# A graph layer with routed experts: router, ranking and dispatch in one pipeline, expert rows added to x in DRAM by scatter

## The edit

Router, ranking and dispatch become one block, together with the experts. The code is written out tile by tile, without loops, up to the experts. In one step DVE does the sums of tile t - 2, the scaling of tile t - 3 and the bias of tile t - 6; after every seventh tile it ranks those seven (`route`, 34 instructions on 56 columns) and adds their counts to running counts (`base`). Every expert has a region of fixed size in `xs`, so that a batch's places are known without the later ones, and POOL scatters a batch while the next is worked on. A row in `xs` has four more columns: the two weights, the first expert's number and the node's number. The second normalisation comes from the first one's variance, without statistics of its own. SP stores x + attention + mixing to `acc`, and the weights of the first two experts are loaded at the start.

The experts multiply their rows by the weight and POOL adds them to `acc` in DRAM by scatter with `compute_op=ALU.add`, one tile after the other. `ys` and the combine are gone; at the end one transfer copies `acc` to `out`. Rows that pad an expert's last tile are written as zeros (`tmpl`) and carry node numbers past the last node. The zero fills are gone.

```diff
-    xs = nc.dram_tensor("xs", [(FMAX + 2) * FT, C], F32).ap()
-    ys = nc.dram_tensor("ys", [FMAX * FT, C], F32).ap()
+    xs = nc.dram_tensor("xs", [X * XCAP * FT, XW], F32).ap()
+    acc = nc.dram_tensor("acc", [NP + 2 * P, C], F32).ap()
...
-                        sp.dma_start(xs.rearrange("(r p) c -> p r c", p=P), bc(zero[:, 0:C], 1, (FMAX + 2) * FT // P)).then_inc(st_zero, 16)
-                        sp.dma_start(ys.rearrange("(r p) c -> p r c", p=P), bc(zero[:, 0:C], 1, FMAX * FT // P)).then_inc(st_zero, 16)
...
                 @block.sync
                 def _(sp):
...
+                    for e in range(2):
+                        sp.dma_start(fw1[:, e, :, :], w1[e].rearrange("(o p) f -> p o f", p=P)).then_inc(ld_w[e], 16)
+                        sp.dma_start(fw2[:, e, :, :], w2[e].rearrange("(m p) c -> p m c", p=P)).then_inc(ld_w[e], 16)
+                    for t in range(NT):
+                        if t + QR < NT:
+                            load(t + QR)
+                        sp.wait_ge(x2_ready, t + 1)
+                        sp.dma_start(acc[t * P:t * P + P, :], xm[:, t, :]).then_inc(st_x2, 16)
...
+                    after(sp, y_sent, total + 1)
+                    sp.sem_inc(passed, 1)
+                    sp.dma_start(out.rearrange("(a b) c -> a (b c)", a=125),
+                                 acc[0:N, :].rearrange("(a b) c -> a (b c)", a=125)).then_inc(st_out, 16)
...
                 @block.gpsimd
                 def _(pool):
+                    def fetch(t):
+                        after(pool, a_used, t - AR + 1)
+                        pool.indirect_dma_start(arow[:, t % AR, :], None, aggs, bass.IndirectOffsetOnAxis(
+                            ap=place_i[:, t:t + 1], axis=0)).then_inc(ld_a[t % AR], 16)
+
+                    for t in range(2 * RB):
+                        fetch(t)
+                    for i in range(NB):
+                        pool.wait_ge(place_ready, i + 1)
+                        for j in range(RB):
+                            s = (RB * i + j) % (2 * RB)
+                            for k in range(2):
+                                pool.indirect_dma_start(xs, bass.IndirectOffsetOnAxis(ap=pstage[:, i % 2, k, j:j + 1], axis=0),
+                                                        xstage[:, s, :], None).then_inc(st_x[s], 16)
+                            if (i + 2) * RB + j < NT:
+                                fetch((i + 2) * RB + j)
...
+                    with loop(pool, 0, n) as i:
+                        gate(pool, y_out, i + 1, passed)
+                        for r in range(2):
+                            pool.indirect_dma_start(acc, bass.IndirectOffsetOnAxis(ap=id_now[:, r:r + 1], axis=0),
+                                                    yo[:, r, :], None, compute_op=ALU.add).then_inc(st_y, 16)
+                        after(pool, st_y, i * 32 + 32)
+                        pool.sem_inc(y_sent, 1)
...
                 @block.scalar
                 def _(act):
...
                     for e in range(X):
+                        if 0 < e < X - 1:
+                            act.wait_ge(w_used, e)
+                            act.dma_start(fw1[:, (e + 1) % 2, :, :], w1[e + 1].rearrange("(o p) f -> p o f", p=P)).then_inc(ld_w[(e + 1) % 2], 16)
+                            act.dma_start(fw2[:, (e + 1) % 2, :, :], w2[e + 1].rearrange("(m p) c -> p m c", p=P)).then_inc(ld_w[(e + 1) % 2], 16)
...
                 @block.vector
                 def _(v):
...
+                            if k % RB == RB - 1:
+                                v.wait_ge(lg_used, k + 1)
+                                route(k // RB)
...
+                            gate(v, y_sent, i + 1, passed)
+                            v.tensor_copy(id_now[:], id_next[:]).then_inc(f_dve, 1)
+                            v.tensor_copy(w_now[:], w_next[:]).then_inc(f_dve, 1)
+                            after(v, f_dve, i * 6 + 6)
+                            gate(v, x_mm, i + 3, passed)
...
                             for r in range(2):
                                 after(v, y_mm, 2 * i + 1 + r)
+                                v.tensor_tensor(yo[:, r, :], bank[5 + r][:, 0:C], fb2[:, e, :], ALU.add).then_inc(y_rows, 1)
+                            for r in range(2):
+                                after(v, y_rows, 2 * i + 2 + r)
+                                ins = v.tensor_scalar(yo[:, r, :], yo[:, r, :], w_now[:, r:r + 1], None, ALU.mult)
+                            ins.then_inc(y_out, 1)
```

More of the change, by code:

```diff
@@ L35 @@
 FT = 256
+XCAP = -(-NP // FT) + 1
 FMAX = (2 * NP - X) // FT + X
+XW = C + 4
+QR, AR, RB = 3, 14, 7
+BIG = 1e30
 LN_EPS = 1e-5
@@ L1440, in _, with load @@
                 def _(sp):
-                    def rows(i):
-                        return xs[bass.ds(i * FT, FT), :].rearrange("(r p) c -> p r c", p=P)
-                    sp.sem_inc(y_stored, 1)
-                    sp.dma_start(xr[:], rows(0)).then_inc(ld_xr, 16)
+                    for dst, src in ((wr[:], wr_in.rearrange("(o p) c -> p o c", p=P)), (br[:], br_in), (nodes[:], node_in)):
+                        sp.dma_start(dst, src).then_inc(ld_wr, 16)
+                    def load(t):
+                        after(sp, q_mm, t - QR + 1)
+                        sp.dma_start(qrow[:, t % QR, :], q2d[t * P:t * P + P, :]).then_inc(ld_q[t % QR], 16)
+                    for t in range(QR):
+                        load(t)
                     for dst, src in ((fb1[:], b1_in), (fb2[:].rearrange("p e c -> p (e c)"), b2_in), (lng[:], lng_in),
@@ new lines, in rows @@
+                    def rows(e, c):
+                        return xs[bass.ds(c * FT + e * XCAP * FT, FT), :].rearrange("(r p) c -> p r c", p=P)
+                    for e in range(X):
+                        n, before = tiles_of(sp, e)
+                        with loop(sp, 0, n) as c:
+                            i = sp.snap(before + c)
+                            after(sp, x_read, i + 1)
+                            sp.dma_start(xr[:], rows(e, c)).then_inc(ld_xr, 16)
+                    total = sp.value_load(xinfo[0:1, X, 0:1], min_val=X, max_val=FMAX)
@@ L1519, in _ @@
                 def _(v):
-                    v.sem_inc(y_free, 1)
-                    def evac(e):
+                    v.sem_inc(x_read, 1)
+                    v.sem_inc(y_rows, 1)
+                    ch = Chain(v, c_dve)
+                    ch.step(v.memset(eps2[:], LN_EPS * LN_EPS))
+                    ch.step(v.memset(tmpl[:], 0.0))
+                    for e in range(X):
+                        ch.step(v.memset(base[:, e:e + 1], float(e * XCAP * FT - 1)))
+                    v.wait_ge(ld_wr, 48)
@@ new lines, in _, with pick @@
+                    v.sem_inc(tmpl_ready, 1)
+                    rank = bc(iota[:, 0:X], 2, RB)
+                    over = "p c t -> p t c"
+                    b3 = both[:].rearrange("p (c t) -> p c t", c=X)
+                    s3 = scan[:].rearrange("p (c t) -> p c t", c=X)
+                    m1, i1, d, ex, m2, i2, w_a, w_b = (best[:, k, :] for k in range(8))
+                    def pick(top, at, hot):
+                        ch.run(v.tensor_reduce(top, lg[:].rearrange(over), AX.X, ALU.max))
+                        ch.run(v.tensor_tensor(low[:], lg[:], bc(top, 1, X), ALU.is_lt))
+                        ch.run(v.scalar_tensor_tensor(out=low[:], in0=low[:], scalar=float(X), in1=rank, op0=ALU.mult, op1=ALU.add))
+                        ch.run(v.tensor_reduce(at, low[:].rearrange(over), AX.X, ALU.min))
+                        ch.run(v.tensor_tensor(hot[:], rank, bc(at, 1, X), ALU.is_equal))
```

541 lines of the change are left out of this document (238 added, 303 removed).

## What the kernel has to compute

```python
xn = layernorm(x)
x = x + gat(xn, edge_index, edge_attr) + mix(xn)
t = layernorm(x)                              # router input
probs = softmax(t @ Wr + br)                  # 8 experts
top_p, top_idx = top_k(probs, 2)
weights = top_p / top_p.sum()
n2 = layernorm(t)                             # expert input
h = gelu((n2 * ln_g[e] + ln_b[e]) @ W1[e] + b1[e])   # 256 -> 1024
y = h @ W2[e] + b2[e]                         # 1024 -> 256
x = x + sum over the two chosen e of weights[e] * y[e]
```

## Where the time went without the edit

| | us |
|---|---|
| median of 3 runs (3987.80 to 3993.49) | 3989.14 |
| the profiled execution | 3993.13 |
| its span, first to last instruction | 3991.3 |
| PE busy (53%) | 2108.1 |
| DVE busy (44%) | 1752.8 |
| POOL busy (31%) | 1221.4 |
| ACT busy (13%) | 516.9 |

### Profiler output for the unedited kernel

How to read it: one execution, slowest core, us unless ns; L and a number is a source line. 1 busy time by engine, 2 the same in 40 slices (tenths; PEclk the granted TensorE clock), 3 DMA queues, 4 the chain that set the end, 5 groups by cost and what they waited for, 6 DMA issues and landing times. The chain is left out here.

```text
span 3991.3 us, 37229 instructions
## 1 busy us (share of the span) xinstructions
PE 2108.1 (53%) x8245; PEld 1594.4 (40%) x8288; DVE 1752.8 (44%) x3314; ACT 516.9 (13%) x1416; POOL 1221.4 (31%) x1359
## 2 busy tenths in 40 slices
PE   0035886445444444444544444455304999999920
PEld 0023654233333333332333233333203888888810
DVE  5824667566565656554555554444400111111122
ACT  0102332000000000000000000111112222222200
POOL 4000000555555454455454451111162000000046
PEclk9567998667677667666667666555557999999965
DMA  4174111333333332223232221111022111111133
GB/s 129 51 258 137 39 37 36 101 89 91 89 81 88 84 90 75 81 80 84 75 91 78 80 76 36 32 32 34 20 93 104 58 56 65 51 56 58 35 92 111
DMA packets 170283, 304.71 MB, mean 76 GB/s; under 512 B 28028, under 2 KB 123728, under 8 KB 169552
## 3 DMA queue, kind: packets, MB, share of 16 engines
q0 software_dynamic: 65392, 195.15, 17.4%
q1 hardware_dynamic: 104800, 108.68, 8.1%
HBM read 214.49 MB, written 89.24 MB: 76 GB/s over the span
## 5 line engine op out<-in xcount | busy, mean ns | idle before, releaser
L810 POOL DMA_INDIRECT hbuf<-table,recb x847 | 805.9, 952 | 773.1 <-issue 723.8
L866 PE MATMUL psum<-msg,ident 128*128 128x256 f32 x1840 | 643.8, 518 | 721.9 <-DVE msg L946 537.2
L866 PEld LDWEIGHTS psum<-msg,ident 128*128 128x128 f32 x1840 | 479.5, 268 | 911.6 <-DVE msg L946 600.9
L946 DVE TENSOR_TENSOR msg<-hbuf,psum 128x1024 f32<-128x1024 f32 x230 | 275.0, 1213 | 292.0 <-remote 257.9
L935 DVE SCALAR_TENSOR_TENSOR prod<-psum,hd 128x1024 f32<-128x1024 f32 x230 | 281.2, 1223 | 274.0 <-remote 176.3
L1490 PE MATMUL psum<-f_xT,fw 128*128 128x256 f32 x1664 | 375.7, 385 | 26.9 <-issue 14.8
L1500 PE MATMUL psum<-fw,hT 128*128 128x256 f32 x1664 | 367.8, 379 | 0.0
L1490 PEld LDWEIGHTS psum<-f_xT,fw 128*128 128x128 f32 x1664 | 320.3, 193 | 75.1 <-issue 29.0
L1500 PEld LDWEIGHTS psum<-fw,hT 128*128 128x128 f32 x1664 | 312.1, 190 | 40.3
L1525 DVE TENSOR_SCALAR f_xT<-psum,lng,lnb 128x256 f32<-128x256 f32 x106 | 52.8, 540 | 560.2 <-PE psum L1477 400.9
L938 DVE TENSOR_REDUCE al<-prod 128x32 f32<-128x1024 f32 x230 | 280.7, 1220 | 7.9
(11 more groups left out here) (296 smaller groups left out, 2429.7 us busy)
## 6 DMA issues: line engine op xcount, KB each, us to landing
fw<-in_w POOLq DMA_DIRECT2D x16, 1024.0 KB, 9.6
xs<-zero SPq DMA_DIRECT2D x1, 14848.0 KB
ys<-zero SPq DMA_DIRECT2D x1, 14336.0 KB
xr<-xs SPq DMA_DIRECT2D x54, 256.0 KB, 2.7
hbuf<-table,recb POOLq DMA_INDIRECT x847
ys<-yo SPq DMA_DIRECT2D x52, 256.0 KB, 2.2
table<-tab SPq DMA_DIRECT2D x49, 136.0 KB
recs<-rec SPq DMA_DIRECT2D x3, 2216.0 KB, 6.7
```

What stands on the lines that cost most here:

```text
L810: pool.indirect_dma_start(hbuf[:, b, s, :], None, table, bass.IndirectOffsetOnAxis(ap=rec_i[:, b, s, REC // 2 - 1:REC // 2], axis=0)).then ...
L866: mm = pe.matmul(AC[:, 0:C], ident[:], msg[:, k % 2, s, :], start=(k == 0 and s == 0), stop=False, skip_group_check=True)
L946: v.tensor_tensor(msg[:, k % 2, :, :].rearrange("p s (h d) -> p s h d", h=HEADS), hbuf[:, b, s, 0:C].rearrange("p s (h d) -> p s h d", h=H ...
```

## Timing with the edit

Change in run time: -11.7%.

The change takes the kernel from 3990.09 to 3522.99 us (medians of 8 runs each; 3514.84 to 3532.02 after): a ratio of 0.8829, interval 0.8816 to 0.8842. The forecast was 3484 us in a range of 3440 to 3600. The profiled execution took 3523.1 us (span 3521.3), against a sum of 3488 us for it: 35 us more.

| | before | after | gain | forecast |
|---|---|---|---|---|
| start of the router block | 2462.1 | 2395.8 | 66 | 56 |
| from there to the first expert product | 585 | 311 | 274 | 315 |
| experts, first product to last sum | 767 | 785 | -18 | -5 |
| from there to the end | 177 | 29 | 148 | 139 |

A forecast was written before the change was run, and what follows sets the result against it. No engine was full in the router, a chain of waits; PE filled the experts. 3993 - 56 (fills) - 315 (router block) + 5 (experts) - 139 (end) = 3488 us, by the median 3484; range 3440 to 3600.

The forecast's parts named there:

- Zero fills: Aggregation start: without the two fills, DVE's copy into `tab` no longer waits 55.86 us; gain 56 us, bounds 50 and 60.
- Start of the pipeline: Router block: tile 3's `qrow` queues behind the weight loads on SP, 9 us, bounds 0 and 15.
- DVE's step and ranking: Router block on DVE: 3.1 us per tile, 152 us in all; 8.4 us per ranking, seven batches 59 us.
- POOL beside DVE: Router block: POOL's gather and two scatters per tile, 3.84 us, 188 us in all, hide under DVE's 211.
- rival 3: Router block: POOL bounds the pipeline at 1.86 us per transfer, 71 us more, 3555 us; chance 0.08.
- PE's clock: Router block: PE at its low clock lengthens batches; 15 us taken, bounds 0 and 40.
- Experts: Expert tiles keep 14.25 us; POOL's round trip L taken as 6 us, free up to 10.1.
- the ring: Experts: DVE and POOL wait on each other past 10.1 us round trip L, with period L + 4.2 us.
- rivals 1 and 2: Experts: slow accumulating scatter; at L = 13, 3637 us, chance 0.13; at L = 22, 4105 us, chance 0.03.
- Weights issued by ACT: Experts: ACT issuing later experts' weights costs 5 us for six changes of expert; bounds 0 and 20.
- Last copy: Kernel end: copying `acc` to `out` takes 28 us, between 18.6 and 37.
- rival 4: Kernel end: the last copy runs on five DMA engines, 60 us, 32 more, 3516 us; chance 0.03.

The follow-up runs named there:

- the paced kernel: Changed kernel with POOL waiting, after each tile's two scatters in the pipeline, until they have landed; 3513.85 us.

## Afterwards

### Why the prediction held, and the step that failed

- *Zero fills*: right in mechanism; 62 us (the run with the fills back, and the start of the aggregation, 608.0 us against 670.6) against 56, a little over the upper bound of 60. The other 4 of the 66 us in the table arise in the aggregation, which the change does not touch.
- *Start of the pipeline*: right in mechanism (`qrow` behind the weights); the stall took 15 us, the upper bound, not 9, of which the run with the weights later gives 9 back.
- *DVE's step and ranking*: both over-priced. Free of waits a step takes 2.1 us (2438.07 to 2440.18 on L1530) and not 3.1, a ranking 6.9 and not 8.4: 22 us a batch where 30 was forecast.
- *POOL beside DVE*: **the step that failed.** POOL's price was right, 1.28 us a transfer and 27 us a batch, and rival 3's 1.86 us did not come. But "it lies beside DVE" was wrong: while the row of transfers lasts, PE's signals come late, and DVE and ACT stand. A batch comes to DVE's 22 us plus the row less its first 8 us: 22 + 27 - 8 = 41 us, as measured, and 22 + 18 - 8 = 32 with 14 transfers (31.6 measured). (The 8 us are fitted to the first case, near the 7 us after which the first delay is seen; the second case tests them.) Against the 32 us a batch of the forecast this costs some 45 us over five batches, the 41 us by which the block missed and a little that other steps gave back. The mark was in the trace of before: "remote" in DVE's waits of the aggregation, 351 us on two lines, which the prediction read past. Luck made the miss small: with DVE at 22 us, POOL's 27 would have bound a batch, and the late signals cost the 14 us from there to 41, 70 us over five batches. The over-priced 32 hid 25 of these.
- *PE's clock*: 0.65 in the pipeline, where 15 of up to 40 us were allowed for it. With PE held by other engines' waits, its share of the 41 us can't be told apart from the last step's, but it does not set the batch: the paced kernel's batches are shorter at 0.57.
- *End of the pipeline*: 26.9 us from the last ranking's end (2679.97 us) to the first expert product; 26 forecast.
- *Experts*: the round trip is 6.7 us (6 taken), free up to at least 9.2 and the ring at 14.0, so the argument on `id_now` and rivals 1 and 2 were priced by the right mechanism and rightly held unlikely. The Trainium skill, "DMA: Bandwidth & Descriptors", section "Rules for kernel authors", was the reason for that wait; by POOL's view of line 1315 such a transfer lands 3.8 us after its issue (3.7 to 7.2), so waiting is cheap here.
- *Weights issued by ACT*: under-priced. 19 us more than before, against 5 with a bound of 20; POOL in ACT's place gives back 14. It is not the issue (0.44 + 0.49 us), nor a blocked one: ACT stands 6.2 us at the branch into its next loop while the DMA engines are full of the weights (share 1.03 from 2783 to 2790 us). Before, POOL issued them when ACT had entered its loop.
- *Last copy*: 21.8 us to land, near the lower bound of 18.6 and not the middle of 28; on 16 engines, so rival 4 did not come. It moves 6.4 MB in 21.8 us, 294 GB/s; the figure of 214 GB/s of the Trainium skill, "DMA: Bandwidth & Descriptors", section "Latency and other measured facts", measured there on copies of another shape, would have made it 30 us by an estimate, and the measurement decides.

So the forecast came true in its sign and within its range; the result stands 35 us above the sum because the misses in the block and in the experts (41 + 13) outweighed two small gains, in the fills' stage and at the end (10 + 9).

### What to carry to other kernels

Work on POOL's queue is not free beside an engine that waits for PE, even where both have time: look for waits in the trace that name no releaser, and set the products they need against the time at which they are used. A row of indirect transfers is better cut by a short wait for landings every six to eight transfers than issued as fast as POOL can. And large loads are better issued when the engines of the chain have entered their loops than just before: not the issue, but the wait at the loop's entry while the transfers run, is the cost.

### What the runs showed of the hardware

*PE's signals and POOL's rows of transfers.* Beside indirect transfers that follow each other at 1.25 to 1.28 us, PE's completed products are seen by DVE and ACT up to 14.6 us late; the first some 7 us after the row's start, the last as it ends. It happens with gathers alone (aggregation) and with scatters and gathers (pipeline); pauses in the rows took all or most of it away (no wait on "remote" with paced scatters, 19 us of 356 in the aggregation). Other signals came at once in the same stretch: SP's store starts 0.03 us after the end of DVE's sum of 2465.92 us, PE's turn 0.14 us after the end of ACT's copy of 2462.30 us. Why PE's are held, and whether by POOL's issuing or by the transfers in flight, no run shows. All runs were recorded by the profiler, the timed ones too, so it is also open whether PE would be held without the recording. The Trainium skill, "SBUF — State Buffer", section "A bandwidth-pool intuition that's wrong (but worth ruling out)", says of that buffer that two operations which slow each other meet a structural stall and do not share bandwidth. Here too bandwidth is not short (DMA share 0.35 from 2420 to 2700 us); whether the hold is such a stall, no run shows. The Trainium skill, "NOTIFIC — the notification-queue block", section "7.1 Overflow: three behaviours, one of which stalls the engine", says that the block that writes the profiler's records can hold an engine in one of its settings; no run here tells whether it did.

*Accumulating scatters.* POOL takes 1.55 us for one of 128 rows, 0.96 for a plain one (medians of lines 1315 and 1303), and it lands in 3.8 us.

*Entering a loop beside large loads.* At the branch into a new loop ACT, DVE and POOL stand 2.4 to 3.0 us, and 5.0 to 6.6 us while 2 MB of weights land, whichever engine issued them; in each gap the trace has a packet of 8 KB on an instruction queue. POOL, which issued the same 2 MB after ACT and DVE had entered their loops, cost the experts 14 us less.
